# Two stages of a four-block network side by side: landmark attention on two lanes, the other blocks on two

**Trace summary.** The page is one execution under the profiler, slowest core; times in us unless marked ns, Lnnn a source line. Parts: engine busy times, 40 slices in busy tenths (PEclk is TensorE's granted clock), DMA queues, the critical chain, the costliest instruction groups (busy, mean ns, idle before and its releaser), DMA issues.

```text
span 3506.0 us, 58694 instructions
## 1 busy us (share of the span) xinstructions
PE 2876.1 (82%) x21827; PEld 2249.4 (64%) x21827; DVE 2199.3 (63%) x7008; ACT 1789.0 (51%) x4471; POOL 1317.6 (38%) x1400
## 2 busy tenths in 40 slices
PE   4779999999999999956878957788768778587886
PEld 2358888888888888844656545575446565365654
DVE  4346666666666666646656775567766567755676
ACT  4644544544454445434555645655546556356564
POOL 2434433433343343428261044721182520547110
PEclk9579999999999999977988868998879898798997
DMA  1000000000000000020000000000000000000000
GB/s 28 1 1 1 2 1 1 1 2 1 1 1 2 1 1 1 1 69 1 1 1 1 1 13 1 1 1 1 7 7 1 1 1 1 12 1 1 1 1 7
DMA packets 18909, 15.83 MB, mean 5 GB/s; under 512 B 2880, under 2 KB 17344, under 8 KB 18624
## 3 DMA queue, kind: packets, MB, share of 16 engines
q1 hardware_dynamic: 18624, 12.07, 1.2%
HBM read 9.97 MB, written 2.10 MB: 3 GB/s over the span
## 4 chain that ended last, share of the span: by engine, by line
PE 23%; POOL 11%; DVE 10%; ACT 9%; DMA 1%; issue 1%; SPq 0%; POOLq 0%; DVEq 0%
ACT work L910 4%; PE psum L1162 3%; POOL work L996 3%; PE psum L857 3%; POOL work L1000 3%; DVE work L784 3%; ACT work L1196 2%; PE psum L1154 2%; PE psum L1170 2%; POOL work L989 2%; POOL work L990 2%; PE psum L859 1%; PE psum L812 1%; PE psum L1043 1%; PE psum L848 1%
## 5 line engine op out<-in xcount | busy, mean ns | idle before, releaser
L626 POOL TENSOR_TENSOR a_turn<-a_turn,a_raw 128x544 f32<-128x544 f32 (+1 forms) x384 | 441.8, 1161 | 806.1 <-DVE a_raw L559 806.0
L410 PE MATMUL psum<-a_state 128*128 128x136 f32 x3072 | 414.3, 287 | 0.5 <-DVE a_state L565 0.5
L415 PE MATMUL psum<-a_raw 128*128 128x136 f32 x3072 | 406.1, 283 | 5.8 <-DVE a_raw L559 5.8
L410 PEld LDWEIGHTS psum<-a_state 128*128 128x128 f32 x3072 | 381.9, 194 | 29.8 <-issue 28.8
L415 PEld LDWEIGHTS psum<-a_raw 128*128 128x128 f32 x3072 | 374.3, 191 | 39.4 <-issue 28.2
L498 ACT ACTIVATE a_turn<-a_state 128x544 f32<-128x544 f32 (+1 forms) x320 | 182.0, 580 | 353.2 <-DVE a_state L565 351.7
L559 DVE SCALAR_TENSOR_TENSOR a_raw<-a_state,psum 128x544 f32<-128x544 f32 x384 | 275.1, 719 | 113.9 <-PE psum L410 109.8
L728 POOL TENSOR_TENSOR small<-small,minus_half 128x2 f32<-128x2 f32 x144 | 99.7, 694 | 641.7 <-DVE small L722 640.8
L565 DVE SCALAR_TENSOR_TENSOR a_state<-psum,a_turn 128x544 f32<-128x544 f32 x320 | 229.9, 722 | 115.9 <-PE psum L415 68.2
L1196 ACT ACTIVATE work<-work,small 128x128 f32<-128x128 f32 (+1 forms) x512 | 190.7, 445 | 174.4 <-DVE small L1227 174.4
L910 ACT ACTIVATE work<-work,small 128x128 f32<-128x128 f32 (+1 forms) x512 | 218.2, 510 | 106.2 <-DVE small L958 106.2
(11 more groups left out here) (244 smaller groups left out, 6712.3 us busy)
## 6 DMA issues: line engine op xcount, KB each, us to landing
stream<-in_x SPq DMA_DIRECT2D x4, 512.0 KB, 6.2
x<-in_x SPq DMA_DIRECT2D x16, 128.0 KB, 2.2
out<-x SPq DMA_DIRECT2D x16, 128.0 KB, 1.8
b_wqkv<-in_b_wqkv SPq DMA_DIRECT2D x2, 768.0 KB, 5.4
f_w<-in_f_w SPq DMA_DIRECT2D x2, 341.0 KB, 6.1
b_rope<-in_b_rope SPq DMA_DIRECT2D x2, 256.0 KB, 4.3
b_wo<-in_b_wo SPq DMA_DIRECT2D x2, 256.0 KB, 5.9
d_w<-in_d_w SPq DMA_DIRECT2D x2, 256.0 KB, 2.8
```

Of the source, the lines that this page charges most:

```text
L410: mm = pe.matmul(out_of(j), st[:, j, 0:P], st[:, j, :], start=True, stop=True)
L415: mm = pe.matmul(out_of(j), diff[:, j, 0:P], diff[:, j, :], start=True, stop=True)
L626: pool.tensor_tensor(lin[:, :, columns], part[:, :, columns], diff[:, :, columns], ALU.subtract).then_inc(*did("pool.lin"))
```

**Timings so far.**

- time, median of 3: 3527.67 us
- profiled execution, its span: 3507.38 us, 3506.0 us
- TensorE (PE) busy: 2876.1 us, 82%
- TensorE weight loads (PEld): 2249.4 us, 64%
- VectorE (DVE) busy: 2199.3 us, 63%
- ScalarE (ACT) busy: 1789.0 us, 51%
- GpSimd (POOL) busy: 1317.6 us, 38%
- DMA: 15.83 MB, mean 5 GB/s

**Computes.**

```python
def A(x):   # landmark attention, 16 heads of 8, 128 landmarks of 2 tokens
    k1 = softmax(Q @ K_lm.T); k2 = softmax(Q_lm @ K_lm.T); k3 = softmax(Q_lm @ K.T)
    V = k2.T / max(sum(k2, axis=-2))      # one maximum over ALL sequences and heads
    for _ in range(6):
        KV = k2 @ V
        V = 0.25 * V @ (13 * I - KV @ (15 * I - KV @ (7 * I - KV)))
    return k1 @ V @ (k3 @ Vals)
def B(x):   # two layers: local attention (8 heads of 64, window 64, rotary), then a gated forward
    ...
def C(x):   # causal attention, 16 heads of 8, a linear bias for each head
    ...
def D(x):   # 8 experts of rank 64, the best two of each token, weighted
    ...
```

**Modification.**

- The kernel-2 stage writes its result to a tensor in device memory, eight heads (512 KB) at a time, and the landmark stage loads it back by quads (256 KB), two quads ahead.
- Lanes 0 and 2 do block A of eight sequences each. Lanes 1 and 3 do blocks B, C and D of sequences 0 to 11, each as soon as its block A has been issued; lanes 0 and 2 do those of the last four after their own block A. All buffers are allocated at once, and block A uses views of the buffers of the other blocks.
- In a step of the inverse, the scaling on ScalarE and the subtraction on GpSimd become one operation on VectorE.
- Each round of TensorE's program now yields a number, and `in_turn` advances the lane whose numbers sum to the least so far. Lane 2 starts at 22, the others at 0.
- Tables, weights and the inputs of the lanes are loaded at the start; the barrier between the second and third stages is gone.

The core of the diff (indentation of whole blocks moved with it):

```diff
+A_LANES, B_LANES = (0, 2), (1, 3)
-def interleave(programs, stagger):
-    left = [[programs[n], n * stagger] for n in range(len(programs))]
+def in_turn(programs, starts):
+    left = [list(entry) for entry in zip(programs, starts)]
+    while left:
+        entry = min(left, key=lambda e: e[1])
+        ended = [next(p, "end") for p in entry[0]]
+        if "end" in ended:
+            left.remove(entry)
+        else:
+            entry[1] += ended[0]
...
+        a_of = {lane: list(range(n, n_seq, len(A_LANES))) for n, lane in enumerate(A_LANES)}
+        late = min(2 * len(A_LANES), n_seq)
+        b_of = {lane: list(range(n, n_seq - late, len(B_LANES))) for n, lane in enumerate(B_LANES)}
+        for n, lane in enumerate(A_LANES):
+            b_of[lane] = list(range(n_seq - late + n, n_seq, len(A_LANES)))
+        kern2_dram = nc.dram_tensor("kern2", [n_seq, P, HEADS_A, P], F32, kind="Internal").ap()
...
 # kernel-2 stage, GpSimd
+                    if stored[lane].count:
+                        pool.wait_ge(*stored[lane].all())
-                            pool.tensor_tensor(kern2[:, h0:h0 + 4, :], exps[h], ...)
+                            pool.tensor_tensor(kern_buf[lane][h], exps[h], ...)
+                    sp.wait_ge(*at("pool.kern1"))
+                    sp.dma_start(kern2_dram[b, :, 4 * g:4 * g + 8, :], k_turn[lane] ...)
...
 # landmark stage, TensorE, after the row of few x kernel 2 of quad g
+                    if after:
+                        sp.wait_ge(*at("pe.row"))
+                        load_kern2(lane, *after)
...
 # a step of the inverse
-    act.activation(part[:, :, columns], st[:, :, columns], ACT.Copy, scale=3.375 * SIGMA / 2.75)
-    pool.tensor_tensor(lin[:, :, columns], part[:, :, columns], diff[:, :, columns], ALU.subtract)
+    dve.wait_ge(*at("dve.diff"))
+    dve.scalar_tensor_tensor(out=lin[:, :, columns], in0=st[:, :, columns], scalar=3.375 * SIGMA / 2.75,
+                             in1=diff[:, :, columns], op0=ALU.mult, op1=ALU.subtract)
...
 # yields of TensorE's programs, some of them
-                            mm.then_inc(*did("pe.product"))
-                            yield
+                        mm.then_inc(*did("pe.product"))
+                        yield 1.9
...
                         if i:
                             mm.then_inc(*did(f"pe.scored{h}"))
-                yield
+                yield 4.5
...
         def pe_sequences(lane):
-            for b in range(lane, n_seq, LANES):
+            for b in b_of[lane]:
+                while b not in a_done:
+                    yield 1.0
...
+        def pe_lane(lane):
+            if lane in a_of:
+                yield from pe_nystrom(lane)
+            yield from pe_sequences(lane)
...
-            interleave([(pe_nystrom(n), dve_nystrom(n), act_nystrom(n), pool_nystrom(n)) ...], 6)
-        nc.all_engine_barrier()
-        interleave([(pe_sequences(n), dve_sequences(n), act_sequences(n), pool_sequences(n)) ...], 3)
+        in_turn([(pe_lane(n), dve_lane(n), act_lane(n), pool_lane(n)) for n in range(LANES)], (0, 0, 22, 0))
```

More of the change, by code:

```diff
@@ new lines, in bass_four_blocks @@
+        stats, moments, deviation, rstd = (raw[n].rearrange("p r m -> p (r m)")[:, 0:n_tiles * w].rearrange(
+            "p (t s) -> p t s", s=w) for n, w in enumerate((6, 2, 1, 1)))
+        root_scale = 1.0 / math.sqrt(math.sqrt(HD_A))
+        ident_load, a_load = Loads(nc, top, "load_ident"), Loads(nc, top, "load_a")
+        sp.dma_start(ident[:, :], io["ident"]).then_inc(*ident_load.one())
+        x_load = []
+        for g in range(0, n_tiles, TG):
+            x_load.append(Loads(nc, top, f"load_x{g}"))
+            sp.dma_start(stream[:, g:g + TG, :], x_dram[:, g:g + TG, :]).then_inc(*x_load[-1].one())
@@ L672, in bass_four_blocks @@
+        for dst, src in ((wq[:, :], "a_wq"), (wk[:, :], "a_wk"), (wv[:, :], "a_wv"), (bq[:, :], "a_bq"),
+                         (bk[:, :], "a_bk"), (bv[:, :], "a_bv"), (pick[:, :], "pick")):
+            sp.dma_start(dst, io[src]).then_inc(*a_load.one())
         x_in = [Loads(nc, top, f"load_x_lane{n}") for n in range(LANES)]
@@ L675, in bass_four_blocks @@
         cd_load = Loads(nc, top, "load_cd")
-        for n in range(min(LANES, n_seq)):
-            sp.dma_start(x_buf[n][:, :, :], x_dram[:, TPS * n:TPS * n + TPS, :]).then_inc(*x_in[n].one())
+        for lane, b in ((lane, b_of[lane][0]) for lane in range(LANES) if b_of[lane]):
+            sp.dma_start(x_buf[lane][:, :, :], x_dram[:, TPS * b:TPS * b + TPS, :]).then_inc(*x_in[lane].one())
         sp.dma_start(band[:, :], io["b_band"]).then_inc(*b_load[0].one())
@@ new lines, in bass_four_blocks @@
+        dve.wait_ge(*a_load.all())
+        dve.tensor_scalar(bq[:, :], bq[:, :], root_scale, None, ALU.mult)
+        dve.tensor_scalar(bk[:, :], bk[:, :], root_scale, None, ALU.mult).then_inc(*norm_step())
+        pe.wait_ge(*ident_load.all())
+        pe.wait_ge(norm_dve, n_norm[0])
+        act.wait_ge(norm_dve, n_norm[0])
+        act.preload_act_table_set(LOG_AND_EXP)
+        pool.wait_ge(*a_load.all())
+        pool.wait_ge(norm_dve, n_norm[0])
+        one = Signals(nc, top, "kern2")
@@ new lines, in bass_four_blocks, with pe_kern2 @@
+        stored = [Loads(nc, top, f"store_kern2_lane{n}") for n in range(LANES)]
+        colmax_done = []
+        def pe_kern2(lane):
+            did, at = one.of(lane)
+            b0 = psum[:, 2 * lane, :]
+            apart = state[lane][:, :, 0:P]
+            exps = (turn[lane][:, 0:4 * P].rearrange("p (j m) -> p j m", j=4), raw[lane][:, 4:8, :])
+            for b in range(lane, n_seq, LANES):
+                if b >= LANES:
+                    pe.wait_ge(*at("dve.colmax1"))
+                for i in range(TPS):
+                    mm = pe.transpose(b0[:, i * P:(i + 1) * P], stream[:, TPS * b + i, :], ident[:, :])
+                mm.then_inc(*did("pe.turned"))
+                yield
+                yield
+                pe.wait_ge(*at("dve.summed"))
+                pe.matmul(b0[:, 0:P], wq[:, :], raw[lane][:, 0, :], start=True, stop=True)
+                pe.matmul(b0[:, P:2 * P], wk[:, :], raw[lane][:, 0, :], start=True, stop=True).then_inc(*did("pe.projected"))
+                yield
+                for g in range(0, QUADS, 2):
+                    if g == 0:
+                        pe.wait_ge(*at("act.k_lm"))
+                        pe.wait_ge(*at("pool.apart"))
+                    for h in range(2):
+                        if g:
+                            pe.wait_ge(*at(f"dve.colmax{h}"))
+                        rows = slice(32 * (g + h), 32 * (g + h) + 32)
+                        pe.matmul(psum[:, 2 * lane + h, :], q_lm[lane][rows, :], apart[rows, :, :], start=True,
+                                  stop=True).then_inc(*did(f"pe.scored{h}"))
+                    yield
+                    yield
+                    for h in range(2):
+                        pe.wait_ge(*at(f"dve.inv{h}"))
+                        inv = small[lane][:, 16 * h + 12:16 * h + 16]
+                        for j in range(4):
+                            mm = pe.matmul(psum[32 * j:32 * j + 32, 2 * lane + h, 0:P], bc(inv[:, j], 32), exps[h][:, j, :],
+                                           start=True, stop=True)
+                        mm.then_inc(*did(f"pe.colsum{h}"))
+                    yield
@@ new lines, in act_kern2 @@
+        def act_kern2(lane):
+            did, at = one.of(lane)
+            b0 = psum[:, 2 * lane, :]
+            exps = (turn[lane][:, 0:4 * P].rearrange("p (j m) -> p j m", j=4), raw[lane][:, 4:8, :])
+            for b in range(lane, n_seq, LANES):
+                act.wait_ge(*at("pe.turned"))
+                act.activation(feat[lane], b0[:, 0:SEQ], ACT.Copy).then_inc(*did("act.copied"))
+                yield
+                yield
+                act.wait_ge(*at("pe.projected"))
+                act.activation(q_lm[lane], b0[:, 0:P], ACT.Identity, bias=bq[:, 0:1], scale=0.5 * root_scale)
+                act.activation(k_lm[lane], b0[:, P:2 * P], ACT.Identity, bias=bk[:, 0:1],
+                               scale=0.5 * root_scale).then_inc(*did("act.k_lm"))
+                yield
+                for g in range(0, QUADS, 2):
+                    for h in range(2):
+                        if g or b >= LANES:
+                            act.wait_ge(*at(f"pool.kern{h}"))
+                        act.wait_ge(*at(f"dve.negated{h}"))
+                        for j in range(4):
+                            mark = act.activation(exps[h][:, j, :], psum[:, 2 * lane + h, j * P:(j + 1) * P], ACT.Exp,
+                                                  bias=small[lane][:, 16 * h + j:16 * h + j + 1], scale=1.0,
+                                                  accum_out=small[lane][:, 16 * h + 8 + j:16 * h + 9 + j])
+                        mark.then_inc(*did(f"act.exped{h}"))
+                    yield
+                    yield
+                    yield
```

(166 more changed lines are left out.)

873 lines of the change are left out of this document (332 added, 541 removed).

**Estimate beforehand.** TensorE was taken to bound the landmark stage, and waits between engines in lockstep rounds the other blocks. Kernel-2 260, landmark lanes alone 200, mixed stretch 2,100 and ends 610 and 220 give 3,390 us, range 3,240 to 3,550.

**Outcome.** Slower: a run takes 13.9% more time than it did.

The changed kernel takes 4019.23 us (median of 4 runs, 4015.28 to 4021.48) against 3526.86 us: a ratio of 1.139, with a 95% interval of 1.1355 to 1.143. It is slower by 492 us, and the forecast was 3,390. The profiled execution has a span of 4020.2 us.

A forecast was written before the change was run, and what follows sets the result against it.

The forecast's parts named there:

- Kernel-2 stage: First stage: its 512 KB stores, 6.2 us each, fit well inside a round, so it stays at 260 us.
- Two landmark lanes alone: Start of block A, first sequence pair: two lanes take 200 us for 150 us of TensorE work.
- The mixed stretch: 14 landmark sequences beside about 9.5 of the other blocks: 1,890 us of TensorE work, 2,100 us at 90% busy.
- The thin ends: After the landmark work: five sequences on four lanes, 610 us, then one and a half on two lanes, 220 us.
- VectorE's 270 us more: Steps of the inverse: the moved operation, 384 times, adds some 270 us to VectorE, over 80% busy when mixed.
- The way to the other side: Mixed stretch: a late lane holds up all, TensorE at 80%, 2,360 us there, kernel 3,650 us; slower given 0.16.

**Why the prediction was wrong.**

The prediction said that the matmuls of block A would fill TensorE's gaps in the other blocks, at 90% busy and a rising clock, and gave the kernel 3,390 us. It takes 4,019 us against 3,527, and the main causes are two. The order by summed lengths lets a lane come back in the queues before the other engines have done their part of its last round, so that TensorE stands; and mixing in itself gains nothing. With the order by lengths and the start of the lanes kept, but rounds of two other lanes forced in between, the changed kernel took 3,743 us: of the 492 us that it lost, 276 came from rounds that follow too soon on those that they depend on. With its lanes in plain turn (one round of each in turn, as in the kernel before) it took 3,820 us. With no mixing at all (the unmixed kernel: four lanes of block A first, then four of the other blocks) the order by lengths took 3,885 us, with two others forced in between 3,498, and plain turn 3,429 to 3,526 us, by how far apart the lanes start.

The terms of the sum, one by one:

- *Kernel-2 stage, 260 us, unhurt by its stores.* The mechanism was right (2.6 us a store), the size was too large: the first step of the inverse starts at 226 us, before and after.
- *Two landmark lanes alone, 200 us.* It took 204 (226 to 430 us).
- *The mixed stretch, 2,100 us: 1,890 us of TensorE's work at 90% busy.* This is the step that failed: it took 2,610 us, for the amount of work that was forecast (14 landmark sequences, and some 9.6 others where 9.5 were expected, by the times of the stores). Of the 510 us more, some 230 are matmuls that took longer than counted and some 280 are idle time. The clock, which was to rise in the work of the other blocks, was 0.89, against 0.99 and 0.86 of the two stages alone. At it the matmuls of a step took 312 and 305 ns on average, where they took 286 and 283 before, and TensorE was busy 2,119 us. It was idle 491 us in place of 210, so busy 81% and not 90%, and nearly all of this time it waited for another engine's part of the lane whose matmul was next. The sum had let work fill gaps as if TensorE could take whatever is ready; in the trace it takes what is next, while a step of another lane, ready for 7 us, stands behind. What counts is how many rounds of other lanes stand between a lane's round and the next that depends on it. In plain turn it is three, for 95% of the rounds of this stretch. By summed lengths 16% of them have one or none. Where it was forced to none for half of the rounds, by giving two rounds of a lane at a time with no mixing, the kernel took 5,541 us.
- *The thin ends, 830 us.* They took 980 (3,040 to 4,020 us): 705 with four lanes, where 610 were forecast, with TensorE busy 70% at a clock of 0.78, and 275 with two, where 220 were forecast, with TensorE busy 67% at 0.67. One sequence more for lanes 1 and 3 and one less for lanes 0 and 2, in plain turn, took the kernel from 3,820 to 3,633 us.
- *VectorE's 270 us more, as a brake.* They came (263 us) and braked nothing: with the subtraction put back on GpSimd the changed kernel took 4,060 us, and the unmixed one in plain turn 3,438 against 3,429.
- *The way to the other side*, a late lane that holds up all others, with TensorE and VectorE both over 80% busy and the kernel at 3,650 us, had the right mechanism in half. TensorE did stay at 81%, as matmuls stood behind those of a late lane, but VectorE was busy 64%, so a full VectorE wasn't the reason; that the share came so close is in part luck. Its time was too low by 370 us, because it kept 1,890 us of work (2,119 measured) and the forecast of the ends.

Undoing the parts one after the other: plain turn gives 199 us, the even split (seven sequences and one) 188, no mixing 204, and what is then left is 98 us faster than the kernel before: 199 + 188 + 204 - 98 = 493. This is a chain of differences, which adds up by itself. The shares depend on the order of undoing, and the first and last step also changed where the lanes start, which alone moved mixed kernels by 111 us and unmixed ones by 97.

Why mixing is no gain even in plain turn: with the even split the mixed stretch has TensorE at 85% (683 of 800 us) at a clock of 0.92. The unmixed kernel has 98% at 1.00 in the landmark stage and 77% at 0.86 behind it. By the unmixed kernel's prices (225 to 1,560 us for 16 landmark sequences, 83 each; stores of finished sequences from 1,943 to 3,362 us, 118 each) the mixed stretch, 14 landmark sequences and some 13 others, would be 14 x 83 + 13 x 118 = 2,700 us; it took 2,800 (440 to 3,243 us), and the ends, 2 x 83 + 3 x 118 = 520 us, took 608. So mixing as a whole cost a little more than it won. Short distances are not the reason, as every round of that stretch has three others before it. It may be that in plain turn every lane waits for the longest round of the four, and that a landmark lane has only one lane of its own kind to fill that time; this was argued from the windows and not tried by itself, so the cause of this part stays open. Other offsets of the mixed lanes took 3,639 to 3,744 us. The Trainium skill, in Perfetto Trace Analysis, Optimization Strategy, says that where the most-contended engine changes between regimes, interleaving them may improve a kernel. By busy share TensorE was the busiest engine of both regimes here (96% and 77%), so the condition wasn't met and no run here tests it; eight mixed kernels took 3,633 to 4,060 us, and the unmixed ones in plain turn 3,429 to 3,526.

The version that beats both kernels is the unmixed one in plain turn with lanes 6 rounds apart: 3,429 us, a ratio of 0.973 [0.964, 0.982]. That its gain is partly the stagger (how many rounds apart the lanes start) is shown by the kernel before with 6 in place of 3 in its third stage (3,484 us) and by the unmixed one with 3 (3,526 us); why 10 is worse again (3,508 us) stays open.

**What to carry to other kernels.**

When several lanes share queues that are served in order, look first at how many rounds of other lanes stand between a round and the next one that needs its result, and keep that number from falling anywhere; an order by the rounds' lengths without load can make it zero. Before costing an overlap of two stages, look at what the fuller one has to lose: beside a landmark stage at 96% busy and a clock of 0.99, mixing as a whole cost more than it won. Count the ends too, where fewer lanes are left.

**What the runs showed of the hardware that was not expected.**

Waits came with a lower granted clock, and so were paid for twice. With two rounds of a lane at a time, TensorE was busy 62% in the other blocks at a clock of 0.68, and 8,898 matmuls took 1,789 us busy (201 ns each), where in plain turn 8,784 took 1,312 us at 0.86 (149 ns each). A mean clock of 0.68 means that TensorE was at 1.2 GHz, its lower level, for much of the stretch, and of the stretches shown here those with the lower clock are the ones in which it stood waiting more. The kernel-2 stage doesn't fit: its first 226 us are listed at 1.00 in the changed kernel and at 0.66 in the kernel before, with TensorE busy 60% and 61% and its matmuls equally long (171 and 170 ns); why stays open.

And the same instructions, in the same kind of turn, moved by 97 us when only the lanes' stagger went from 3 to 6 rounds, and back by 80 us at 10.
